# Last two node tiles interleaved with buffers of their own, and the first layer's source rows stored whole before its destination rows

**Profiler page.** The page is one execution under the profiler, slowest core; times in us unless marked ns, Lnnn a source line. Parts: engine busy times, 40 slices in busy tenths (PEclk is TensorE's granted clock), DMA queues, the critical chain, the costliest instruction groups (busy, mean ns, idle before and its releaser), DMA issues. The chain is left out here.

```text
span 4601.0 us, 99818 instructions
## 1 busy us (share of the span) xinstructions
PE 3392.1 (74%) x23396; PEld 2824.9 (61%) x23396; DVE 2842.7 (62%) x7938; ACT 1637.0 (36%) x2837; POOL 3239.3 (70%) x3402
## 2 busy tenths in 40 slices
PE   6677677776677777777667767767689888888876
PEld 5666666665566666666566666666555566666654
DVE  5677665565466666666445555555444577777776
ACT  3232232322123323323223333232265565655513
POOL 6777777776677777777577777777567777777720
PEclk8899989999799989989788888888765699999999
DMA  8777777776577777777455555555333566666663
GB/s 260 168 188 184 183 187 185 187 185 164 142 180 183 186 185 184 185 185 183 126 147 152 151 150 152 152 149 153 111 94 91 135 170 166 171 172 167 170 159 98
DMA packets 730807, 752.43 MB, mean 164 GB/s; under 512 B 124399, under 2 KB 632328, under 8 KB 730590
## 3 DMA queue, kind: packets, MB, share of 16 engines
q0 software_dynamic: 146432, 382.32, 30.0%
q1 hardware_dynamic: 474398, 315.72, 28.5%
q10 hardware_dynamic: 109888, 53.39, 4.1%
HBM read 584.33 MB, written 166.72 MB: 163 GB/s over the span
## 5 line engine op out<-in xcount | busy, mean ns | idle before, releaser
L722 POOL DMA_INDIRECT G<-B_table,idx x2496 | 2381.5, 954 | 835.7 <-issue 736.4
L1060 PE MATMUL PO<-hot,M 128*128 128x126 f32 x9984 | 1458.9, 307 | 105.5 <-ACT M L887 104.0
L1060 PEld LDWEIGHTS PO<-hot,M 128*128 128x128 f32 x9984 | 1381.1, 222 | 195.6 <-ACT M L887 136.0
L887 ACT ACTIVATE M<-M 128x1024 f32<-128x1024 f32 x624 | 659.6, 1057 | 1925.1 <-DVE M L1730 1921.9
L1730 DVE TENSOR_TENSOR M<-PX,G 128x1024 f32<-128x1024 f32 x624 | 763.5, 1224 | 934.0 <-DMA G<-B_table,idx 872.6
L725 POOL DMA_INDIRECT sorted_messages<-G,idx x832 | 807.1, 970 | 282.1 <-issue 211.1
L1080 PE MATMUL PX<-A,hotT 126*128 126x256 bf16 x2496 | 420.6, 296 | 393.4 <-DVE M L1730 367.0
L1080 PEld LDWEIGHTS PX<-A,hotT 126*128 126x128 bf16 x2496 | 237.7, 104 | 481.8 <-issue 337.1
L1315 PE MATMUL PT<-M,hT 128*128 128x128 f32 x2496 | 363.7, 292 | 111.6 <-DVE agg L2047 82.5
L1315 PEld LDWEIGHTS PT<-M,hT 128*128 128x128 f32 x2496 | 314.9, 198 | 158.8 <-issue 69.2
L1693 DVE TENSOR_SCALAR hotT<-rel,node_of 126x512 bf16<-126x512 bf16 x834 | 315.7, 379 | 22.6 <-PE PO L1296 13.4
(11 more groups left out here) (216 smaller groups left out, 3665.2 us busy)
## 6 DMA issues: line engine op xcount, KB each, us to landing
rel<-relative_targets SPq DMA_DIRECT2D x834, 126.0 KB
hT<-sorted_messages SPq DMA_DIRECT2D x312, 258.0 KB
sorted_messages<-inv ACTq DMA_DIRECT2D x404, 129.0 KB
G<-B_table,idx POOLq DMA_INDIRECT x2496
A<-A_table SPq DMA_DIRECT2D x624, 63.0 KB
A_table<-node_w SPq DMA_DIRECT2D x98, 192.0 KB
sorted_messages<-G,idx POOLq DMA_INDIRECT x832
B_table<-node_w SPq DMA_DIRECT2D x98, 128.0 KB
```

What stands on the lines that cost most here:

```text
L722: pool.indirect_dma_start(out=G[:, u, j * H:(j + 1) * H], out_offset=None, in_=B_d[l][:, :], in_offset=at).then_inc(s_G[u], 16)
L887: act.activation(M[:, u % 2, :], M[:, u % 2, :], ACT.Relu).then_inc(s_M, 1)
L1060: mm = pe.matmul(PO[:, s, h * WIN3:(h + 1) * WIN3].rearrange("p (r w) -> p r w", r=3), M[:, s, j * H + h * P:j * H + (h + 1) * P], hot[:, ...
```

**Timings so far.**

- median of three runs: 4604.57 us
- profiled execution, its own time: 4602.73 us
- its span: 4601.0 us
- POOL busy: 3239.3 us (70%), gathers alone 2381.5 us in 2496 instructions
- PE, DVE, ACT busy: 3392.1, 2842.7, 1637.0 us
- POOL's idle time before layer 1's first gather: 37.88 us, at 1171.28 us
- POOL's idle time before layer 2's first gather: 31.50 us, at 2252.99 us
- last message add of layer 2; first scatter of the filter layer: 3300.44 us; 3348.36 us
- window 11 to 84 us (table stage): DMA share 0.88, 298 GB/s
- table stage: first B add, last A remainder on DVE: 14.94 us, 76.31 us

**Computes.**

```python
def conv(h, l):                       # three layers, D = 128, H = 256
    m = relu(concat(h[dst], h[src] - h[dst]) @ phi_w1[l] + phi_b1[l]) @ phi_w2[l] + phi_b2[l]
    agg = segment_sum(m, dst) / deg
    return relu(agg @ psi_w1[l] + psi_b1[l]) @ psi_w2[l] + psi_b2[l]
h = relu(conv(x, 0)) + x @ proj_w + proj_b
h = relu(conv(h, 1)) + h
x = layernorm(x + conv(h, 2))
# filter layer
W = ssp(f_ij @ W_f1 + b_f1) @ W_f2 + b_f2
agg = segment_sum((x @ W_in2f)[src] * W * rcut, dst)
x = layernorm(x + ssp(agg @ W_o1 + b_o1) @ W_o2 + b_o2)
```

**Change tried.** In layer 0's table stage the 26 pairs of B rows are computed and stored first, through four PSUM banks and four staging slots; POOL's first gathers wait for B alone. The 26 pairs of A rows follow; DVE, not POOL, takes the third part. The SP queue issues the weight loads among A's stores. At a layer's end tile 47 starts before the last group is summed, and tiles 47 and 48 go step by step with two sets of buffers (`work`, `last_work`).

```diff
+            for q in range(PAIRS):                       # PE
+                if q * 2 * P == EARLY:
+                    pe.wait_ge(s_xT, 16)
+                if q >= 4:
+                    pe.wait_ge(s_bev, q - 3)
+                first_table(q, 1, s_tpB)
             pe.wait_ge(s_w1, 1)
-            for k in range(CHUNKS):
-                tables(k)
+            for q in range(PAIRS):
+                if q < 4:
+                    pe.wait_ge(s_bev, PAIRS)
+                else:
+                    pe.wait_ge(s_lo, q - 3)
+                first_table(q, 0, s_tpA)
...
-            for k in range(CHUNKS):                      # DVE
-                split_tables(k)
+            for q in range(PAIRS):
+                first_B(q)
+            for q in range(PAIRS + 1):
+                if q < PAIRS:
+                    first_remainder(q)
+                if q > 0:
+                    first_third(q - 1)
...
+            def first_B(q):
+                dve.wait_ge(s_tpB, q + 1)
+                slot_stored(dve, s_storeB, q)
+                dve.tensor_tensor(out=B_slot(q), in0=table_rows_p(q), in1=b1_bc[:, 0:1, :].to_broadcast([P, 2, H]),
+                                  op=ALU.add).then_inc(s_bev, 1)
+            def first_remainder(q):
+                dve.wait_ge(s_at, q + 1)
+                dve.tensor_tensor(out=table_rows_p(q), in0=table_rows_p(q), in1=A3_slot(q)[:, :, 0, :],
+                                  op=ALU.subtract).then_inc(s_ar, 1)
+            def first_third(q):
+                dve.wait_ge(s_am, q + 1)
+                dve.tensor_tensor(out=A3_slot(q)[:, :, 2, :], in0=table_rows_p(q), in1=A3_slot(q)[:, :, 1, :],
+                                  op=ALU.subtract).then_inc(s_lo, 1)
...
-                store_tables(0)                          # SP
-                store_tables(1)
+                for q in range(PAIRS):
+                    store_first_B(q)
...
                 for to, of in loads[0:8]:
                     sp.dma_start(to, of).then_inc(s_w, 16)
-                store_tables(2)
-                store_tables(3)
+                for q in range(0, 6):
+                    store_first_A(q)
...
-                stored(pool, l)                          # POOL
+                if l == 0:
+                    first_stored(pool, s_storeB)
+                else:
+                    stored(pool, l)
...
+                if nodes:                                # PE, ahead of the last group's sum
+                    pe.wait_ge(s_acc, (l + 1) * GROUPS - 2)
+                    edge_sums(l, NB - 2)
                 sum_messages(l, (l + 1) * GROUPS - 1, 1, UNROLL - 1)
+            def node_rest(l):                            # PE
+                a, b = NB - 2, NB - 1
+                edge_sums(l, b, last_work)
+                hidden_nodes(l, a)
+                if l == LAYERS - 1:
+                    filter_rows(a - 1)
+                hidden_nodes(l, b, last_work)
+                for step in (update_nodes, table_rows) if l < LAYERS - 1 else (update_nodes,):
+                    step(l, a)
+                    step(l, b, last_work)
...
             def node_rest(l):                            # DVE
+                if l == 0:
+                    inverse_counts(b, last_work)
+                means(l, b, last_work)
+                new_rows(l, a)
+                new_rows(l, b, last_work)
+                if l < LAYERS - 1:
+                    for t, w in ((a, work), (b, last_work)):
+                        table_parts(l, t, w)
+                        third_rows(l, t, w)
...
-                for t in range(LOOPED, NB):
-                    node_whole(l, t)
```

More of the change, by code:

```diff
@@ L59 @@
 LOOPED = ROUNDS - BEHIND
-assert LOOPED < NB <= CHUNKS * CT
+assert LOOPED == NB - 2 and NB <= CHUNKS * CT
 TAILS, HEADS = PARTS * (PART_HALVES - FULL_HALVES), PARTS * NB
@@ L180, in build, with B_slot, A3_slot @@
         Bst0 = G[:, 2:4, :].rearrange("p u (s t f) -> p (u s) t f", s=2, t=2)
[L182 to L186, removed]
+        def B_slot(q):
+            return Bst0[:, q % 4, :, :]
+        def A3_slot(q):
+            return A3st0[:, q % 4, :, :, :]
         far_B = G[:, 0, 0:H]
@@ L255, in build, with node_work @@
         PT = ps("PT", [P, 2, 512])
[L256 to L260, removed]
+        NodeWork = namedtuple("NodeWork", "z_p u_p v_p pr_p A_p B_p x1T_p hf_p h_n m_n share_n x_n u_n A3_n B_n H3_n x1T_n x1_n moments_n std_n rstd_n st_n")
+        def node_work(words, small, U_bank, A_bank, B_bank):
+            A3 = words[:, 0:3 * H // 2].bitcast(BF16).rearrange("p (c f) -> p c f", c=3)
+            H3 = words[:, 0:3 * D // 2].bitcast(BF16).rearrange("p (c f) -> p c f", c=3)
+            at = 5 * H // 2
+            h, m, share, x = (words[:, at + k * D:at + (k + 1) * D] for k in range(4))
+            u = words[:, at + 4 * D:at + 6 * D].rearrange("p (h n) -> p h n", h=2)
+            return NodeWork(
+                z_p=U_bank[:, 0:D], u_p=U_bank[:, D:3 * D], v_p=U_bank[:, 3 * D:4 * D], pr_p=U_bank[:, 0:D],
+                A_p=A_bank[:, 0:H], B_p=B_bank[:, 0:H], x1T_p=A_bank[:, 0:P], hf_p=B_bank[:, 0:D],
+                h_n=h, m_n=m, share_n=share, x_n=x, u_n=u, A3_n=A3, B_n=words[:, 3 * H // 2:5 * H // 2],
+                H3_n=H3, x1T_n=words[:, 2 * D:3 * D], x1_n=words[:, 3 * D:4 * D],
+                st_n=small[:, 0:6], moments_n=small[:, 6:9], std_n=small[:, 9:10], rstd_n=small[:, 10:11])
+        by_two = G[:, 2:4, :].rearrange("p u w -> p (u w)")
+        work = node_work(node_w[:, :], small_n[:, 0, :], PX[:, 2, :], PX[:, 3, :], PT[:, 0, :])
+        last_work = node_work(by_two, small_n[:, 1, :], PX[:, 0, :], PX[:, 1, :], PT[:, 1, :])
         node_tile = lambda t: bass.ds(t * P, P)
@@ L319, in build, with slot_stored, first_stored @@
         s_storeA = [sem(f"A_rows_stored{i}") for i in range(4)]
[L320 to L325, removed]
+        def slot_stored(eng, s_store, q):
+            if q >= 4:
+                eng.wait_ge(s_store[q % 4], q // 4 * 16)
+        def first_stored(eng, s_store):
+            for slot in range(4):
+                eng.wait_ge(s_store[slot], len(range(slot, PAIRS, 4)) * 16)
         def stored(eng, n):
             if n == 0:
[L330 to L333, removed]
+                first_stored(eng, s_storeB)
+                first_stored(eng, s_storeA)
             else:
@@ L452, in store_B_rows, with store_first_B, store_first_A @@
-            def store_B_rows(l, t):
+            def store_first_B(q):
+                sp.wait_ge(s_bev, q + 1)
+                sp.dma_start(B_d[0][q * 2 * P:(q + 1) * 2 * P, :].rearrange("(t p) f -> p t f", p=P),
+                             B_slot(q)).then_inc(s_storeB[q % 4], 16)
+            def store_first_A(q):
+                sp.wait_ge(s_am, q + 1)
+                sp.wait_ge(s_lo, q + 1)
+                sp.dma_start(A3_d[0][q * 2 * P * 3:(q + 1) * 2 * P * 3, :].rearrange("(t p c) f -> p t (c f)", p=P, c=3),
+                             A3_slot(q).rearrange("p t c f -> p t (c f)")).then_inc(s_storeA[q % 4], 16)
@@ L463, in load_x_rows @@
-            def load_x_rows(t):
-                if not (isinstance(t, int) and t < 1):
-                    sp.wait_ge(N.h, (LAYERS - 1) * NB + t)
[L467 to L473, removed]
+                             w.A3_n.rearrange("p c f -> p (c f)")).then_inc(N.storeA, 16)
+            def load_x_rows(t, w=work):
+                if w is last_work:
+                    sp.wait_ge(s_add, LAYERS * GROUPS)
+                elif not (isinstance(t, int) and t < 1):
+                    sp.wait_ge(N.h, (LAYERS - 1) * NB + t)
+                sp.dma_start(w.x_n, xN[node_tile(t), :]).then_inc(N.x, 16)
@@ L516, in _ @@
                     sp.dma_start(to, of).then_inc(s_w, 16)
-                store_tables(4)
-                store_tables(5)
+                for q in range(6, 12):
+                    store_first_A(q)
                 for to, of in loads[16:]:
@@ L522, in _ @@
                 sp.dma_start(bf2_row[0:3, :], b_f2.to_broadcast([3, D])).then_inc(s_w, 16)
-                for k in range(6, CHUNKS):
-                    store_tables(k)
+                for q in range(12, PAIRS):
+                    store_first_A(q)
                 sp.wait_ge(s_route0, 2)
@@ L560, in _ @@
                                 edge_loads(l, i, stores=True)
-                            for t in range(LOOPED - 2, NB):
+                            for t in range(LOOPED - 2, NB - 1):
                                 store_node_rows(l, t)
+                            store_node_rows(l, NB - 1, last_work)
                         else:
@@ L570, in _ @@
                                 store_filter_rows(i - BEHIND - 2)
-                            load_x_rows(LOOPED)
-                            for t in range(LOOPED - 2, LOOPED):
+                            load_x_rows(NB - 2)
+                            load_x_rows(NB - 1, last_work)
+                            for t in range(LOOPED - 2, NB - 1):
```

(160 more changed lines are left out.)

187 lines of the change are left out of this document (79 added, 108 removed).

**Estimate beforehand.** POOL, with back-to-back gathers, was taken to bound the message layers, so only its standstills could move the end: 22 us won at layer ends minus 1 us at the start, 21 us, gives 4583.5 us, range 4572 to 4595.

**Effect.** About level: a run takes 0.35% less time than it did.

The changed kernel takes 4586.47 us (median of 12 runs, 4581.63 to 4596.64) against 4604.51 us before: ratio 0.9965, 95% interval 0.9957 to 0.9973, so 18.0 us (0.4%) faster.

A forecast was written before the change was run, and what follows sets the result against it.

The forecast's parts named there:

- the three layer ends: Ends of layers 0, 1 and 2: interleaving tiles 47 and 48 removes one tile's period each; gain 8 + 6 + 8, 22 us.
- what is given back: At each layer end: tile 48's waits behind tile 47's steps, and tile 47's edge sums, cost an estimated 2.3 us.
- about 1 us is lost: Layer 0's start: gathers begin earlier, but buffers fill and POOL resumes slightly late; about 1 us lost, 6 us won with few stalls.
- its seventeenth gather: POOL in layer 0: resumes about 5 us after the first add, at 105 us, where this gather was due at 104.1 us.
- the first gather: POOL at the start of layer 0: waiting for B alone allows it near 44 us instead of 84.12 us.
- the last third part of A done: Layer 0's table stage: at about 1.6 us a pair plus stalls, A would end near 88 to 91 us against 77 us.
- the first message add: DVE in layer 0: needs all of A, so it comes near 100 us against 92.53 us.

The follow-up runs named there:

- run 26: Not a label of a run: the words are from "POOL has run 26 subtractions", a verb and a count of subtractions (128x512, bf16 from f32).

**Why the prediction came out right, and where it was wrong.**

The forecast was 4583.5 us (4572 to 4595); 4586.5 us were measured, 18.0 us less than before. That the total is right is in part luck. In a second profile of the changed kernel, whose span is 18.0 us below that of the profile before, the start loses 17.9 us where 1 us was forecast, the three layer ends win 28.2 us where 22 us were, and the filter layer, for which the forecast had no term, wins 7.7 us. The two gains that it did not have made up for most of the loss that it did not have.

**The main cause of the gain is the interleaving of the last two node tiles.** Put alone into the kernel before, it took the kernel from 4609.4 to 4578.6 us, ratio 0.9931 (0.9915 to 0.9948). The forecast said that at each of three layer ends one tile's serial period (10.3, 8.3 and 10.0 us) goes and about 2.3 us are given back: 8 + 6 + 8 = 22 us. To measure it, each profile was cut at POOL's seventeenth gather of layer 0, at its first gathers of layers 1 and 2 and at its first scatter, so that each of three stretches holds one layer end. On the mean of six profiles with the new ends and two with the old ones, these stretches are 10.3, 5.8 and 9.4 us shorter, 25.5 us. The mechanism was right; what is given back is 0, 2.5 and 0.6 us, so in layers 0 and 2 that term was too large, and layer 1's stretch alone varies by 6 us between profiles of the changed kernel. Tile 47's edge sums, means and (in layer 0) inverse counts are done before the last accumulation, and tile 48 takes over its place behind it: its sums start 0.34 us after that accumulation starts in layer 0 (1167.24 and 1167.58 us).

**The step that failed is the start: "about 1 us is lost".** The forecast let POOL issue its seventeenth gather near 105 us; it came at 126.4 and, in a second profile, 122.9 us. Of those 18 to 21 us, 16.4 us are a single DVE instruction. The cast of the destinations, for which PE's first products wait, with the first table product behind them in PE's order, took 17.00 us instead of 0.60 us, because the change took the third part of A, and the wait for ACT that went with it, away from POOL, whose 26 memsets then ran as one train from 4.07 to 21.80 us. The forecast counted POOL's lost work as nothing, and never asked what the rest of its loop would do with no wait left. The cause is shown from both sides: with the memsets held until after DVE's first casts the cast took 0.60 us and the changed kernel 4574.9 us instead of 4586.5 us; with nothing but the memsets moved to the front, the kernel before took 4624.0 us against 4609.4 us.

The Trainium skill (SBUF — State Buffer, sections "SBUF: two separate sides" and "Who interferes with whom") tells of one port pair shared by DVE and GpSimd as an exclusive lock: whichever of a DVE operation in a two-port mode (casts are named among those that can run in one) and a GpSimd operation starts first holds it for the whole instruction, and the other blocks. The trace agrees on the blocking: the cast took 17.00 us beside the memsets. That this cast runs in a two-port mode no run here shows. The trace adds that the cast did not get in between one memset of 0.73 us and the next, but ended only after all 26.

**What was right about the start.** With the memsets held back, the changed kernel is nearly what the forecast had described: the first gather at 41.44 us (forecast near 44), the last third part of A done at 91.3 us (88 to 91), the first message add at 100.72 us (near 100), the seventeenth gather at 108.0 us (105). The two profiles with the old table stage and its own spacing of the memsets have that gather at 105.0 and 107.6 us. Starting the gathers 43 us earlier buys nothing: four groups of buffers hold 16 gathers, the first add, which frees the first buffer, stands behind all of A, and the copy of the indices for the seventeenth gather stands behind the second add; POOL idles for 46.70 us there.

Without the train of memsets, the new order still costs more than the forecast's 1 us. Set it beside the kernel that has the new ends and the third part on DVE but stores B and A of a pair together: POOL's seventeenth gather comes 1.9 us later (108.0 against 106.1 us), layer 1's first gather 6.5 us later (1166.25 against 1159.80 us), and the gain over the kernel before is 34.5 us against 40.7 us. Where the 4.5 us inside layer 0 come from is not shown.

**What the forecast left out on the other side.** It had no term for the filter layer, whose code is unchanged, and that is 6.5 and 7.7 us shorter in the two profiles of the changed kernel. The change removes 26 subtractions from POOL, and in all eight profiles a scatter takes 969 to 971 ns where POOL has run them and 959 or 960 ns where it has not; there are 832, so 10 ns each are 8.3 us of POOL's time. With 26 such subtractions added as idle work to the changed kernel with its memsets held back, its gain over the kernel before fell from 34.5 to 23.0 us; with them moved from POOL to DVE in the kernel with the new ends alone, the gain rose from 30.8 to 40.7 us. So taking them out of POOL's program is the cause of the shorter scatters, as both directions show. Whether it matters that they ran or only that they stand in the program was not separated, and why scatters are slower 3 ms later is open.

The sum by the second profile: 17.9 us lost in the start, 10.9 + 9.0 + 8.3 us won in the stretches with the layer ends, 7.7 us won in the filter layer. The first profile has 21.4 lost, 10.6 + 3.0 + 9.2 and 6.5 won; the 6 us between them in layer 1 and the 3.4 us in the start are spread between executions of one kernel, and the runs do not say where it comes from. The gain itself is known no better than to some 5 us: 18.0 us in one comparison and 22.9 us in another, in which the kernel before took 4604.5 and 4609.4 us.

**What to carry to other kernels.**

When work is moved off an engine, read what is left in that engine's program: the wait that went with the work may have been what spaced out its other instructions, and a train of POOL memsets without a gap can hold up a small DVE cast on which everything waits. Starting a producer earlier is worth only what its buffers can hold until the consumer starts: find the first instruction that needs a buffer back or new indices, and sum the path to that one. And time the parts of a double change apart: here the better half alone, with the third part on DVE, was 40.7 us faster than the kernel before, and the whole 18.0 to 22.9 us.

**What the runs showed of the hardware.**

- A DVE cast (128x848, int32 to f32), 0.60 us with no memset beside it, took 16.90 to 17.00 us in three profiles in which POOL ran 26 memsets (128x768 f32, 0.73 us each) back to back across it, and ended within half a microsecond of the last one. It did not slip in between two memsets.
- Among POOL's mixed work DVE was held up for less. In the kernel before, a DVE tensor_scalar (128x848 f32), 0.59 us in the changed kernel, took 2.21 us from 76.92 us, beside POOL's subtraction (76.83 us), memset (77.92 us) and subtraction (78.62 us). It ended 0.46 us after that memset, as the cast did after the last of its 26, while the subtraction behind it took 1.51 us instead of 1.16 us. The kernel with the new ends alone shows the same (2.21 us and 1.50 us).
- DVE's bias adds, which read PSUM, ran at 0.69 us each beside the same train when it was moved to 12.63 us, so not every DVE instruction is held up.
- An indirect scatter issued by POOL takes 969 to 971 ns in programs where POOL has run 26 subtractions (128x512, bf16 from f32) at the start, and 959 or 960 ns where it has not (four profiles each). The gathers (954 to 956 ns) do not show it.
